# Two graph layers over an 8192 x 8192 adjacency: the stores of the transposed blocks issued by ScalarE instead of SyncE

### What is the reference?

```python
# layer 0
A0 = a * A;  A0[diag] += 1 - a
x = layernorm(x + relu((1 / A0.sum(1))[:, None] * (A0 @ x) @ W.T + b))
# layer 1
def lap(A, x): d = 1 / sqrt(A.sum(-1)); return d[:, None] * (A @ (d[:, None] * x))
z  = leaky_relu(lap(A, x) @ W1 + b1, 0.1)
d2 = maximum(|z_i|^2 + |z_j|^2 - 2 z_i.z_j, 0)
S  = exp(-sqrt(d2 + 1e-10) / 2), kept only at the 4 largest of each row
x  = layernorm(x + lap(S + A, x) @ W2 + b2)
```

### What does the change do?

The function `save_at` moves from SyncE's program to ScalarE's, with the same wait, the same transfer and the same semaphore. SyncE keeps the loads and all other transfers. On ScalarE a store stands behind the copy and the high half of its step. (The first two steps lose an `if` that is always true.)

```diff
@@ SyncE
-            def save_at(g):
-                _, b, c = chunks[g // 2]
-                n = sts[g]
-                sp.wait_ge(at_done, n + 1)
-                sp.dma_start(at_dram[b * NB + c][:, 2 * (g % 2):2 * (g % 2) + 2, :],
-                             a_t[n % ATS][:, :, :]).then_inc(at_out[n % ATS], 16)
...
                 phase, b, c = chunks[k]
-                if kept[k]:
-                    save_at(2 * k)
                 if k + SLOTS < CH1:
                     load_a(k + SLOTS)
-                if kept[k]:
-                    save_at(2 * k + 1)
@@ ScalarE
+            def save_at(g):
+                _, b, c = chunks[g // 2]
+                n = sts[g]
+                act.wait_ge(at_done, n + 1)
+                act.dma_start(at_dram[b * NB + c][:, 2 * (g % 2):2 * (g % 2) + 2, :],
+                              a_t[n % ATS][:, :, :]).then_inc(at_out[n % ATS], 16)
...
             for g in range(2):
-                if kept[0]:
-                    evac_at(g)
+                evac_at(g)
                 evac_hi(g)
+                save_at(g)
...
                     if kept[g // 2 + 1]:
                         evac_at(g + 2)
                     evac_hi(g + 2)
+                    if kept[g // 2 + 1]:
+                        save_at(g + 2)
```

### Where does the old version spend its time?

One profiled execution on the slowest core, in us unless ns is written; L12 is line 12 of the kernel. 1 busy time (PEld: TensorE's weight loads), 2 busy tenths in 40 slices (PEclk: granted clock), 3 DMA queues, 4 the chain that ended last, 5 costly groups with the idle time before them and its releaser, 6 DMA issues.

```text
span 4134.6 us, 49351 instructions
## 1 busy us (share of the span) xinstructions
PE 3824.5 (92%) x18114; PEld 2868.5 (69%) x18114; DVE 3072.8 (74%) x2660; ACT 2460.9 (60%) x2852; POOL 1729.1 (42%) x1316
## 2 busy tenths in 40 slices
PE   6788888999999999999999999999999998788897
PEld 5666777777888888877775666666666665566665
DVE  5666666666666655688887988888888889688887
ACT  5656565656555555577774566666666665555554
POOL 3333333333333333300001455555555553766664
PEclk9999999999999999999999999999999999899999
DMA  9999999999999999999891133333333332799997
GB/s 314 327 328 325 322 328 316 329 319 328 317 324 316 312 313 304 291 349 340 341 340 47 68 121 122 121 109 119 114 103 114 112 105 86 276 329 332 337 341 261
DMA packets 350368, 1033.49 MB, mean 250 GB/s; under 512 B 28176, under 2 KB 80272, under 8 KB 299952
## 3 DMA queue, kind: packets, MB, share of 16 engines
q1 hardware_dynamic: 341936, 1013.55, 72.2%
q0 software_dynamic: 8192, 16.79, 1.2%
HBM read 732.63 MB, written 297.60 MB: 249 GB/s over the span
## 4 chain that ended last, share of the span: by engine, by line
PE 58%; DMA 18%; DVE 12%; ACT 6%; issue 3%; POOL 2%; SPq 1%; ACTq 0%; POOLq 0%; DVEq 0%
DMA at_scratch<-a_t 10%; DMA a_nat<-at_scratch 8%; PE acc L1009 8%; DVE a_lo L759 7%; PE t_ps L995 7%; PE t_ps L1102 7%; PE acc L1011 7%; PE acc L1010 7%; PE t_ps L1104 5%; PE t_ps L1103 5%; PE t_ps L1110 5%; ACT a_hi L592 4%; PE x_ps L1019 2%; PE x_ps L1017 2%; PE x_ps L1018 2%
## 5 line engine op out<-in xcount | busy, mean ns | idle before, releaser
L759 DVE TENSOR_TENSOR a_lo<-t_ps,a_hi 128x1024 fp32r<-128x1024 f32 x512 | 626.0, 1224 | 664.4 <-ACT a_hi L592 663.3
L592 ACT ACTIVATE a_hi<-a_nat 128x1024 fp32r<-128x1024 f32 x784 | 820.4, 1058 | 478.7 <-PE acc L1011 240.1
L452 POOL TENSOR_TENSOR fold<-a_nat 128x1024 f32<-128x1024 f32 x256 | 617.2, 2411 | 1085.7 <-DVE rparts L765 1074.6
L1009 PE MATMUL acc<-a_hi,v_hi 128*128 128x512 f32 x2208 | 952.7, 431 | 101.2 <-DVE a_lo L759 71.3
L598 ACT ACTIVATE a_t<-t_ps 128x1024 f32<-128x1024 f32 x512 | 526.3, 1028 | 696.6 <-DMA at_scratch<-a_t 484.4
L1011 PE MATMUL acc<-a_lo,v_hi 128*128 128x512 f32 x2208 | 878.5, 398 | 0.0
L1010 PE MATMUL acc<-a_hi,v_lo 128*128 128x512 f32 x2208 | 875.0, 396 | 0.0
L759 DVE TENSOR_TENSOR a_lo<-a_nat,a_hi 128x1024 fp32r<-128x1024 f32 x586 | 710.8, 1221 | 138.8 <-ACT a_hi L592 132.2
L700 ACT ACTIVATE sc<-t_ps 128x1024 f32<-128x1024 f32 x512 | 525.7, 1028 | 418.1 <-PE t_ps L1110 401.6
L954 DVE MAX8 rparts<-sc 128x8 f32<-128x8192 f32 x64 | 556.3, 8692 | 209.8 <-ACT sc L700 209.8
L995 PE MATMUL t_ps<-consts,a_nat 128*128 128x128 f32 x4096 | 550.2, 279 | 169.9 <-issue 81.7
(11 more groups left out here) (97 smaller groups left out, 3868.8 us busy)
## 6 DMA issues: line engine op xcount, KB each, us to landing
a_nat<-at_scratch SPq DMA_DIRECT2D x392, 1024.0 KB
a_nat<-in_adj_dram SPq DMA_DIRECT2D x256, 1024.0 KB
at_scratch<-a_t SPq DMA_DIRECT2D x512, 512.0 KB, 8.1
u_scratch<-u_sb SPq DMA_DIRECT2D x63, 256.0 KB, 2.0
y<-u_scratch SPq DMA_DIRECT2D x32, 256.0 KB, 2.7
term<-in_x_dram SPq DMA_DIRECT2D x16, 256.0 KB, 9.4
x_scratch<-y SPq DMA_DIRECT2D x16, 256.0 KB, 9.5
term<-x_scratch SPq DMA_DIRECT2D x64, 64.0 KB, 1.8
```

The source lines that it names most:

```text
L452: nc.gpsimd.tensor_tensor(fold[k % 2][:, :, :], a_nat[k % SLOTS][:, :, 0:IB // 2], a_nat[k % SLOTS][:, :, IB // 2:IB], ALU.add).then_inc(f ...
L592: nc.scalar.activation(a_hi[split_of[g]][:, :, :], src, ACT.Copy).then_inc(hi_done, 1)
L759: nc.vector.tensor_tensor(a_lo[split_of[g]][:, :, :], src, a_hi[split_of[g]][:, :, :], ALU.subtract).then_inc(lo_done, 1)
L1009: nc.tensor.matmul(into[:, :], hi[:, j, :], a, start=start, stop=False)
```

### How fast was the old version?

| | |
|---|---|
| time, median of 3 runs | 4151.12 us (4148.25 to 4154.2) |
| the profiled execution's own time | 4136.39 us |
| its span | 4134.6 us |
| TensorE busy | 3824.5 us (92%) |
| VectorE busy | 3072.8 us (74%) |
| ScalarE busy | 2460.9 us (60%) |
| GpSimd busy | 1729.1 us (42%) |
| DMA queue q1 (all loads and stores of SyncE) | 1013.55 MB, 72.2% of 16 engines' span |
| stores of the transposed blocks | 512, 512 KB each, median 8.1 us to landing |

### What was expected?

It took the DMA engines to bound the first stage from 400 to 1200 us and TensorE from 1200 us on. 4151 - 12 (fuller mix), with ScalarE's 164 us of issuing hidden, gave 4139 us, 8 times in 10 between 4070 and 4195.

### What happened to the run time?

The kernel now needs 2.7% less time.

| | before | after |
|---|---|---|
| time, median | 4150.69 us (4 runs) | 4037.45 us (4033.15 to 4050.94, 4 runs) |
| ratio to before | | 0.9732, 95% interval 0.9708 to 0.9756 |
| the profiled execution's own time, span | 4136.39, 4134.6 us | 4039.22, 4037.4 us |
| end of phase 0 (start of its last copy to `u_sb`) | 1748.4 us | 1639.5 us |

The change is 113 us faster; 12 us were forecast. Phase 0, the first stage, alone ends 109 us earlier in the profile.

The account below looks back on a forecast made before the run.

Parts of the forecast that it names:

- the step that took a share of 0.99 for the limit: First stage, 400 to 1200 us: DMA engines limit at 0.99 busy, 323 GB/s, so the 238.2 us wait is not counted.
- a fuller mix of loads and stores: First stage: DMA rate rises from the mean of 323 to 326 GB/s, about 1% of 1200 us, 12 us gained.
- Its fear for the loads: First stage: if stores pass the loads, loads land later, as DMA engines have nearly no idle time; no size given.
- The feared way to slower: ScalarE, transpose to low half: store leaves only after the high half; a quarter of 164 us issuing stays, about 4192 us.

### Why was the prediction wrong: the step that took a share of 0.99 for the limit?

**The cause.** The change made the kernel 113 us faster (ratio 0.9732) because the store of each chunk's second half no longer stands behind a 1 MB load on SyncE's queue. Before, it landed 9.6 us after its issue (first halves: 6.6 us), and as there are only three copy buffers, ScalarE's copy two chunks on waited for it; ScalarE's high half, VectorE's low half and TensorE's matmuls stood behind that copy. After the change both halves land in about 7 us, the copies' wait for landings from 400 to 1200 us falls from 238.2 to 79.0 us, the stores' share of the chain of work that ended last in 200 to 1000 us falls from 34.5% to 5.5%, and the first stage ends 109 us earlier (1748.4 to 1639.5 us).

An estimate from the traces agrees that this wait set the pace. Between the copy of a second half and the copy that reuses its buffer lie 1.03 us of copy and 9.8 us from its end to the landing, 10.9 us in all. That span is two chunks less the distance between the starts of a chunk's two copies, which is at least 1.83 us (one pair starts at 548.25 and 550.08 us). So on average a chunk takes no less than (10.9 + 1.83) / 2 = 6.4 us; it took 6.65 us from 200 to 1000 us, and 6.02 us after the change. With 7.0 us to land, the same three buffers ask for (7.0 + 1.03) x 2/3 = 5.4 us a chunk, so that they no longer set the pace. From 800 us on TensorE does, busy 393 us of 400; before that it shares the chain with the loads, for which it waits about 24 us between 200 and 1000 us.

**The step that failed.** The prediction saw that ScalarE's copies wait 238 us for landings, but held that a shorter wait would only make loads land later, "as the DMA engines have nearly no idle time to give", and left the 238 us out of its sum. This read the DMA share of 0.99 as a full pipe. The runs show that it was not one. With the arithmetic left out and loads and stores of the same size on one queue, the engines moved 408 GB/s at a share of 1.03, against 323 GB/s at 0.99 in the kernel. And the kernel itself, with six copy buffers and every store still on SyncE's queue, moved 369 GB/s from 400 to 800 us. The trace of before held a warning: from 1200 us on TensorE was the limit, and the DMA share was still 0.98 while only 314 GB/s moved. The Trainium skill, page Perfetto Trace Analysis, section Identifying the Most-Contended Engine, says that for DMA HBM utilization (HBM is the memory) is to be used instead of occupancy, since 16 DMA engines make occupancy misleading. The 323 and 408 GB/s, at almost the same share, agree with it.

**What was right.** The prediction named the wait for landings and that stores now pass the loads, and it forecast a faster kernel, but for another reason: its whole gain of 12 us was a fuller mix of loads and stores, from the mean of 323 to the best stretch of 326 GB/s. The rate rose to 365 GB/s from 400 to 800 us, because the copies waited less and not because of the mix. Its fear for the loads was right: from 200 to 1000 us they land 10.0 us after their issue, against 8.6 before. It cost little: TensorE waits about 24 us for them in that time, where before it waited for none.

**What was wrong on the other side.** The feared way to slower was that the store would leave only after the high half. In the trace after the change it is issued 0.03 us (median) after its copy ends, while the high half is running, and the issue takes 0.33 us of ScalarE's queue beside arithmetic that fills 2.1 us of a step of 3 us. So the store does not wait for the high half. What the issuing alone costs no run isolates.

**The rival, that a second queue gives the engines a higher rate, fell in every run that could tell.** Transfers alone moved 408 GB/s on one queue and 402 on two. Six copy buffers with every store still on SyncE's queue, landing as late as ever (9.0 us), took 4005.42 us, ratio 0.966. Both stores ahead of the load, on one queue, took 4049.33 us, ratio 0.9774. With only the first halves moved to ScalarE's queue the second halves still landed after 9.5 us and the kernel took 4173.21 us, ratio 1.0065, while only the second halves moved gave 4060.2 us, ratio 0.9796. Six copy buffers and all stores on ScalarE's queue took 4025.91 us, no less than the six buffers alone. Nor was it that loads were issued sooner because SyncE no longer waits for copies: from 200 to 1000 us TensorE waited for no load in the kernel before. The Trainium skill, page DMA: Bandwidth & Descriptors, section Rules for kernel authors, says that spreading DMAs over the issuing engines does not help bandwidth, since all run on the same 16 engines; the transfers alone agree. The same section of the Trainium skill says, too, that spreading only saves issue time, and there the measurement differs: the issue was not late before either (0.03 us after the copy, median), and what the second queue saved was the place behind a load.

**What stays open.** Why the kernel with only the first halves on the second queue is 0.65% slower than before stays open, and so does why moving only the second halves gave three quarters of the gain, and what the slow packets of the kernel before waited for (below).

### What carries over to other kernels?

A DMA share near 1 is no proof of a bandwidth limit: compare the GB/s with what the same packets reach alone, or with another stretch of the same trace, before writing off a wait for a landing. With few buffers, time to landing is a term of the loop: issue-to-landing plus the copy, divided by the number of buffers, is a floor for the step, and in-order loops stall on the slowest of the landings, so split them by their place behind a load before averaging. Where such a floor binds, first try what is cheapest, more buffers or a store ahead of the load in the same queue; a second queue helps only as a way around the line.

### What did the runs show of the hardware?

- A packet of 2,048 bytes took 84 ns (median) in the kernel before from 200 to 1000 us, and as much in the first stage of transfers alone (loads and stores on one queue). But its 99th percentile was 635 ns in the kernel and 91 ns alone, and its mean 113 against 85 ns; for 4,096 bytes the means were 173 and 162 ns. The recorded share counts the longer packets as busy. An estimate from the 62,553 and 30,853 packets of these sizes: 28 and 11 ns more each are 16% of the time of the 16 engines, most of the gap between 323 and 408 GB/s.
- Without arithmetic, loads alone moved 385 to 387 GB/s, stores alone 405, both together 402 to 409, from one queue or two within 2%.
- In the kernel before, a store of 512 KB issued just behind a 1 MB load on the same queue landed 9.6 us after its issue, one that was not 6.6 us; from a queue without loads both took about 7 us.
- A store written behind an arithmetic instruction in ScalarE's program is issued while that instruction runs, as soon as its own wait is met (542.40 us, with the high half running from 542.26 for 1.02 us).
